# Output projection of a Mamba-2 layer: sums of squares taken four chunks at a time, with fixed leads between the engines

## The edit

The sum over the 8 tiles is made by three additions of halves in place of one reduction. The sums of four chunks are kept in `g_red`, and four small matmuls stand together in the middle of the second of these four chunks (n % 4 is 1), so that `g_red` of the following two chunks has to be there by then. Mean, root and inverse are computed for four chunks at once, and the additions to `acc` follow five chunks behind the low part. The weights of the next group are split three chunks later than the start of a group, one tile per chunk, so that the last three tiles of a group fall into its own first three chunks in VectorE's order. In the first chunk the weights' low parts come ahead of the squares.

```diff
-                for c in range(TC):
-                    n = j * TC + c
-                    dve.wait_ge(s4["hi"], at4(n))
-                    dve.tensor_tensor(g_lo[:, c % GB], chunk(n, c), ...)
-                    dve.wait_ge(s4["sq"], at4(n))
-                    dve.wait_ge(s4["sum_full"], at4(n - 2))
-                    dve.tensor_reduce(g_red[:, c % 2], g_sq[:, c % 2].rearrange("p k l -> p l k"), AX_X, ALU.add).then_inc(s4["red"], 1)
-                    if isinstance(n, int) and n == 0:
-                        for i in range(LATE, KG):
-                            weights_lo(0, 0, i)
-                    if not isinstance(n, int) or n >= 1:
-                        mean(n - 1, (c - 1) % TC)
-                    if not isinstance(n, int) or n >= 2:
-                        finish(n - 2, (c - 2) % TC)
-                    if not isinstance(j, int) or j + 1 < RG:
-                        for i in duty(j, c):
-                            weights_lo(j + 1, 1 - k, i)
+                AHEAD = 3
+                def weight_at(n):
+                    m = n - AHEAD
+                    return (m // KG + 1, m % KG) if 0 <= m < (RG - 1) * KG else None
...
+                def squares_of(n, c):
+                    q = g_sq[:, c % 2]
+                    dve.wait_ge(s4["sq"], at4(n))
+                    link(dve.tensor_tensor(q[:, 0:4], q[:, 0:4], q[:, 4:8], ALU.add))
+                    link(dve.tensor_tensor(q[:, 0:2], q[:, 0:2], q[:, 2:4], ALU.add))
+                    dve.wait_ge(s4["sum_full"], at4(n // NC - 2))
+                    dve.tensor_tensor(g_red[:, (n // NC) % 2, n % NC], q[:, 0], q[:, 1], ALU.add).then_inc(s4["red"], 1)
...
+                BEHIND = NC + 1
+                def late(m):
+                    if m % NC == 0:
+                        inverse(m // NC)
+                    finish(m)
+                for n in range(RG * TC):
...
+                    dve.wait_ge(s4["hi"], at4(n))
+                    dve.tensor_tensor(g_lo[:, c % GB], chunk(n, c), ...)
+                    if n == 0:
+                        for i in range(LATE, KG):
+                            weights_lo(0, i)
+                    if n >= BEHIND and n % NC == 1:
+                        mean(n // NC - 1)
+                    squares_of(n, c)
+                    if w:
+                        weights_lo(*w)
+                    if n >= BEHIND:
+                        late(n - BEHIND)
...
             def _(pe):
                 lend4(pe, "sum_full", "out_full")
-                pe.wait_ge(ready4, 1)
...
-                            if i == KG // 2:
-                                pe.wait_ge(s4["red"], at4(n))
-                                pe.wait_ge(s4["ms"], at4(n - 2))
-                                pe.matmul(sum_bank[:, c % 2, 0:2], g_red[:, c % 2], one_col[:], start=True, stop=True).then_inc(s4["sum_full"], 1)
+                        if i == KG // 2 and n % NC == 1:
+                            h = n // NC
+                            if h == 0:
+                                pe.wait_ge(ready4, 1)
+                            pe.wait_ge(s4["red"], at4(h * NC + NC - 1))
+                            pe.wait_ge(s4["ms"], at4(h - 2))
+                            for q in range(NC):
+                                total = pe.matmul(sum_bank[:, h % 2, 2 * q:2 * q + 2], g_red[:, h % 2, q], one_col[:], start=True, stop=True)
+                            total.then_inc(s4["sum_full"], 1)
```

More of the change, by code:

```diff
@@ L54 @@
 WARM = 28
+SQ = 32
 def mm3(pe, out, a_hi, a_lo, b_hi, b_lo, first, last):
@@ L1068, in layer_kernel @@
             g_sq = sb("g_sq", [P, 2, KG, CH])
-            g_red = sb("g_red", [P, 2, CH])
+            g_red = sb("g_red", [P, 2, NC, CH])
+            one_col = sb("one_col", [P, 2])
             o_hi = [o_hi0, sb("o_hi1", [P, KG, HID], F32R)]
             o_lo = [o_lo0, sb("o_lo1", [P, KG, HID], F32R)]
-            one_col = sb("one_col", [P, 2])
-            rms = sb("rms", [P, 4, 4])
+            rms = sb("rms", [P, 2, 4, NC])
             out_bank = pb("out_bank", [P, OB, HID])
@@ L1085, in chunk @@
                 return g_first[n] if early(n) else g_raw[:, c // NC, :, bass.ts(c % NC, CH)]
[L1087 to L1094, removed]
+            AHEAD = 3
+            MEAN, ROOT, INV, NEWTON = range(4)
+            def weight_at(n):
+                m = n - AHEAD
+                return (m // KG + 1, m % KG) if 0 <= m < (RG - 1) * KG else None
             bb = ExitStack()
@@ L1138, in _, with weights_hi @@
                 lend4(act, "hi", "sq", "root")
-                def weights_hi(j, k, i):
+                def weights_hi(j, i):
                     if i == 0:
@@ L1144, in weights_hi @@
                         act.wait_ge(o_loaded[i // HALF], (j + 1) * 16)
[L1145 to L1153, removed]
-                    for c in range(TC):
-                        n = j * TC + c
[L1156 to L1166, removed]
-                        if not isinstance(n, int) or n >= 1:
-                            root(n - 1, c - 1)
-                        if not isinstance(j, int) or j + 1 < RG:
-                            for i in duty(j, c):
-                                weights_hi(j + 1, 1 - k, i)
@@ L1173, in _, with root @@
-                groups(act, group)
-                root(RG * TC - 1, TC - 1)
+                    act.wait_ge(s4["out_full"], at4((j - 1) * TC - 1))
+                    act.activation(o_hi[j % 2][:, i], o_raw[i], ACT.Copy,
+                                   scale=nw_now[:, j % 2, i:i + 1]).then_inc(s4["o_hi"], 1)
+                def root(h):
+                    act.wait_ge(s4["ms"], at4(h))
+                    act.activation(rms[:, h % 2, ROOT], rms[:, h % 2, MEAN], ACT.Sqrt).then_inc(s4["root"], 1)
@@ new lines, in _ @@
+                for n in range(RG * TC):
+                    j, c = n // TC, n % TC
+                    if early(n):
+                        act.wait_ge(first_loaded, 32)
+                    elif c % NC == 0:
+                        act.wait_ge(g_loaded[c // NC], (j + 1) * 16)
+                    elif n == 2:
+                        act.wait_ge(g_loaded[0], 16)
+                    raw = chunk(n, c)
+                    act.wait_ge(s4["out_full"], at4(n - GB))
+                    act.activation(g_hi[:, c % GB], raw, ACT.Copy).then_inc(s4["hi"], 1)
+                    act.wait_ge(s4["red"], at4(n - 2))
+                    act.activation(g_sq[:, c % 2], raw, ACT.Square).then_inc(s4["sq"], 1)
+                    if n >= NC + 1 and n % NC == 1:
+                        root(n // NC - 1)
+                    if weight_at(n):
+                        weights_hi(*weight_at(n))
@@ L1176, in _ @@
+                root(RG * BATCH - 1)
             @block.vector
@@ L1179, in _ @@
                 dve.memset(one_col[:], 1.0).then_inc(ready4, 1)
[L1181 to L1198, removed]
+                links = [0]
@@ new lines, in link @@
+                def link(ins):
+                    links[0] += 1
+                    ins.then_inc(chain4, 1)
+                    dve.wait_ge(chain4, links[0])
+                def squares_of(n, c):
[5 more added lines that the diff above has]
+                    dve.tensor_tensor(g_red[:, (n // NC) % 2, n % NC], q[:, 0], q[:, 1], ALU.add).then_inc(s4["red"], 1)
@@ new lines, in mean, with inverse @@
+                def mean(h):
+                    r = rms[:, h % 2]
+                    dve.wait_ge(s4["sum_full"], at4(h))
+                    dve.wait_ge(s4["added"], at4((h - 2) * NC + NC - 1))
+                    sums = sum_bank[:, h % 2, 0:2 * NC].rearrange("p (c w) -> p c w", w=2)[:, :, 0]
+                    dve.tensor_scalar(r[:, MEAN], sums, 1.0 / (KG * P), RMS_EPS, ALU.mult, ALU.add).then_inc(s4["ms"], 1)
+                def inverse(h):
+                    r = rms[:, h % 2]
+                    dve.wait_ge(s4["ms"], at4(h))
+                    dve.wait_ge(s4["root"], at4(h))
+                    link(dve.reciprocal(r[:, INV], r[:, ROOT]))
+                    link(dve.tensor_tensor(r[:, NEWTON], r[:, INV], r[:, INV], ALU.mult))
+                    link(dve.scalar_tensor_tensor(r[:, NEWTON], r[:, NEWTON], -0.5, r[:, MEAN], ALU.mult, ALU.mult))
+                    dve.scalar_tensor_tensor(r[:, INV], r[:, NEWTON], 1.5, r[:, INV], ALU.add, ALU.mult).then_inc(s4["rs"], 1)
@@ L1199, in finish @@
+                def finish(n):
+                    c = n % TC
+                    dve.wait_ge(s4["rs"], at4(n // NC))
                     dve.wait_ge(s4["out_full"], at4(n))
-                    if isinstance(n, int) and n == 0:
+                    if n == 0:
                         dve.wait_ge(acc_loaded, 16)
-                    dve.scalar_tensor_tensor(acc[:, c], out_bank[:, c % OB], r[:, 2:3], acc[:, c],
+                    dve.scalar_tensor_tensor(acc[:, c], out_bank[:, n % OB], rms[:, (n // NC) % 2, INV, n % NC:n % NC + 1], acc[:, c],
@@ L1203, in finish, with weights_lo @@
```

(53 more changed lines are left out.)

## What the kernel has to compute

```python
xg = scan_out * silu(gate)                       # 1024 tokens x 8192 channels
xr = xg.reshape(b, L, G, INTER // G)             # G = 8 groups of 1024 channels
xr = xr * rsqrt(mean(xr * xr, axis=-1) + EPS)    # one factor per token and group
return (xr.reshape(b, L, INTER) * norm_weight) @ out_proj_w.T   # to 512 columns
```

## Baseline

| what | value |
|---|---|
| profiled execution, its own time | 1616.02 us |
| its span in the trace | 1614.2 us |
| granted TensorE clock, mean of the span | 0.996 |
| TensorE busy, share of the span | 99% |
| VectorE busy, share of the span | 75% |
| first matmul of the last stage | 1244.32 us |
| last addition to `acc` | starts 1611.03 us, takes 0.75 us |
| load of `g_raw` for chunks 2 and 3, issued at 1241.37 us | lands 5.7 us later |
| VectorE, `g_red`, 1024 elements | 1977 ns each |
| VectorE, `g_lo`, 1024 elements | 1218 ns each |
| VectorE, an operation on 1 element of `rms` | 159 ns each |
| VectorE, one tile of the weights' low part | 743 ns each |
| VectorE, one addition to `acc` | 751 ns each |
| weight load of TensorE, 128 columns | 188 ns each |
| weight load of TensorE, 64 columns | 137 ns each |

### Its profile

How to read it: one execution, slowest core, us unless ns; L and a number is a source line. 1 busy time by engine, 2 the same in 40 slices (tenths; PEclk the granted TensorE clock), 3 DMA queues, 4 the chain that set the end, 5 groups by cost and what they waited for, 6 DMA issues and landing times. The chain is left out here.

```text
span 1614.2 us, 28676 instructions
## 1 busy us (share of the span) xinstructions
PE 1593.4 (99%) x10460; PEld 1350.7 (84%) x10460; DVE 1206.4 (75%) x2040; ACT 1199.6 (74%) x2348; POOL 818.2 (51%) x495
## 2 busy tenths in 40 slices
PE   8999999999999999999999999999997999999999
PEld 6788888888888888888888888888886888888887
DVE  6877667676776777676776767676767899988886
ACT  4675688888888888888888888888887454444442
POOL 2253377676767677676767677776765000000000
PEclk9999999999999999999999999999999999999999
DMA  3022355555464645555464645455456633443321
GB/s 127 27 91 66 115 160 185 175 167 193 154 205 147 203 155 180 181 171 189 154 206 149 202 154 188 172 170 189 156 219 224 243 127 130 156 157 110 125 105 53
DMA packets 125899, 253.43 MB, mean 157 GB/s; under 512 B 8768, under 2 KB 44736, under 8 KB 123584
## 3 DMA queue, kind: packets, MB, share of 16 engines
q1 hardware_dynamic: 125760, 251.59, 45.4%
HBM read 212.76 MB, written 38.80 MB: 156 GB/s over the span
## 5 line engine op out<-in xcount | busy, mean ns | idle before, releaser
L59 PE MATMUL bank<-x_hi,w_hi 128*128 128x512 f32 x1152 | 462.3, 401 | 0.0
L61 PE MATMUL bank<-x_hi,w_lo 128*128 128x512 f32 x1152 | 449.6, 390 | 0.0
L60 PE MATMUL bank<-x_lo,w_hi 128*128 128x512 f32 x1152 | 448.5, 389 | 0.0
L260 DVE SCALAR_TENSOR_TENSOR hs<-bank,par,hs 128x511 f32<-128x511 f32 (+2 forms) x384 | 287.1, 748 | 176.1 <-ACT hs L252 167.1
L885 ACT ACTIVATE em<-rows,cs_tok 128x128 f32<-128x128 f32 x1024 | 312.0, 388 | 3.8 <-DMA rows<-cs_rows 3.8
L1035 POOL TENSOR_TENSOR cg<-grow,c_ch 128x768 f32<-128x768 f32 x128 | 295.7, 2335 | 3.5 <-DMA grow<-cs_grow 3.5
L157 POOL TENSOR_TENSOR w_lo<-w_raw,w_hi 128x1024 fp32r<-128x1024 f32 x73 | 223.7, 3064 | 105.5 <-ACT w_hi L153 105.4
L61 PEld LDWEIGHTS bank<-x_hi,w_lo 128*128 128x128 f32 x1152 | 216.3, 188 | 46.3
L60 PEld LDWEIGHTS bank<-x_lo,w_hi 128*128 128x128 f32 x1152 | 217.1, 188 | 40.7 <-issue 0.5
L59 PEld LDWEIGHTS bank<-x_hi,w_hi 128*128 128x128 f32 x1152 | 217.0, 188 | 40.5 <-issue 0.5
L1026 POOL TENSOR_TENSOR xw<-xd,to_end 128x384 f32<-128x384 f32 x128 | 104.1, 835 | 258.8 <-DVE xd L953 258.8
(11 more groups left out here) (167 smaller groups left out, 2729.8 us busy)
## 6 DMA issues: line engine op xcount, KB each, us to landing
rows<-cs_rows SPq DMA_DIRECT2D x128, 512.0 KB, 5.6
grow<-cs_grow SPq DMA_DIRECT2D x128, 384.0 KB, 7.1
w_raw<-w_pairs SPq DMA_DIRECT2D x73, 512.0 KB, 5.0
gated<-yg SPq DMA_DIRECT2D x128, 256.0 KB, 6.1
g_raw<-gated SPq DMA_DIRECT2D x15, 2048.0 KB, 8.1
cb<-w_out SPq DMA_DIRECT2D x16, 1024.0 KB, 7.1
cb<-x SPq DMA_DIRECT2D x4, 512.0 KB, 5.3
x_plus_ffn<-m_sb SPq DMA_DIRECT2D x8, 256.0 KB, 2.0
```

The costliest lines, as they stand in the source:

```text
L59: pe.matmul(out, a_hi, b_hi, start=first, stop=False)
L60: pe.matmul(out, a_hi, b_lo, start=False, stop=False)
L61: return pe.matmul(out, a_lo, b_hi, start=False, stop=last)
L260: dve.scalar_tensor_tensor(dst[:, back:], bank[:, 0:SEQ - back], now[:, TAPS - 1 - back:TAPS - back], dst[:, back:], ALU.mult, ALU.add).th ...
```

## A guess before measuring

The prediction took TensorE to bound the last stage, busy for all 338.0 us between 1262 and 1600 us. It added 2.1 us at the start to 1616.1 us, giving 1618.2 us, range 1614.6 to 1621.2.

## On the chip

Change in run time: +0.41%.

The changed kernel takes 1622.37 us (median of 7 runs, 1620.53 to 1624.42); the kernel before took 1615.87 us beside it. The ratio is 1.0041 with a 95% interval of 1.0031 to 1.0051: about 6.5 us slower. The execution that was profiled after the change is the longest of the seven, 1624.42 us, with a span of 1622.7 us; the one of before was 1616.02 us, with a span of 1614.2 us.

The account below looks back on a forecast made before the run.

Parts of the forecast that it names:

- the start of the last stage: At the last stage's start, TensorE waits about 2.3 us and saves some 0.25 before chunk 2: 2.1 us added.
- The wait at the first sums: At the first four sums, TensorE waits about 2.3 us for `g_red` of chunk 3, ready at about 1256.9 us.
- Four sums together save nothing: In the last stage, four sums standing together cost TensorE 0.9 us, four times the 0.22 of one sum.
- VectorE's saving buys nothing: In the last stage, VectorE's cheaper sums, about 1.4 us in place of 1.98, gain nothing by themselves.
- The tail stays the same: At the kernel's end, the tail was claimed to stay unchanged.
- The strongest rival, late weights at the handover: At seven group handovers, VectorE lags 1.3 us with the last weight tile: 3.5 us more, 1621.7 us; no own chance given.

## Afterwards

### Why the prediction was wrong

The prediction was 1618.2 us with an upper bound of 1621.2; the time is 1622.37. It named the right direction and one of the two causes. The step that failed is a term that its sum puts at nothing: the pace of the big matmuls. The one term that it has, 2.1 us for the start of the last stage, was too small as well.

**The main cause, missed.** The sum has no term for the pace of the big matmuls, as if the change left them alone. It doesn't leave their operands alone. The new order of allocation puts the weights of every second group, `o_hi1` and `o_lo1`, 32 bytes past a multiple of 64, and every matmul that streams them takes 0.233 us and not 0.227. Over the 32 chunks of 24 matmuls in these groups that is about 4.7 us of the 7.5 us by which the last stage grew. Put back alone, the place shortens the last stage by 4.7 us and brings the time to 1617.94 us, from 1.0041 to 1.0017 of the kernel before; moved alone in the kernel before, it lengthens the stage by 4.2 us and brings the time to 1620.30 us, 1.0030 of it. In the full diff this is a mere declaration that has moved, and the prediction passed over it. The Trainium skill's page SBUF — State Buffer, section Operand start alignment, asks that an operand start at a multiple of its element's size, 4 bytes here, and says of this rule that it is "about legality, not speed"; both places meet it, and they differ by 2.7% in pace.

**The wait at the first sums, right.** It was forecast from VectorE's queue at 2.3 us, with `g_red` of chunk 3 ready at about 1256.9 us. Measured: ready at 1257.2 us, in an execution that began the stage 0.6 us later, and a wait of 2.4 us. That the wait agrees to 0.1 us is in part luck. Counted from the start of the stage, VectorE was ready 0.3 us sooner than forecast, and TensorE arrived 0.5 us sooner, because fewer of its first matmuls ran at the lower clock in that execution.

**What follows from the wait, missed.** Behind it the granted clock is 0.52 for 3.4 us, close to the lower of TensorE's two levels, 1.2 GHz, where the kernel before stayed at 1.00. Some nine matmuls start up to 0.43 us apart and not 0.23, about 1.7 us more. The Trainium skill's page TensorE: Matmul & The Clock Gate, Part 1, lists two states of the clock, 1.2 and 2.4 GHz; the granted clock of 0.50 from 1244.3 to 1246.4 us and of 1.00 from 1262 to 1600 us agrees. Not all of it was lost: up to the first matmul of the second group the changed kernel needs 51.24 us and the kernel before 47.98, 3.3 us more, less than the wait and the slow matmuls together. The wait of about 0.25 us at chunk 2 is saved, and the clock rose sooner at the start of that execution: seven of its first matmuls start over 0.4 us apart, and nine before. So the term of the start, forecast at 2.1 us, measures 3.3 us. With the weights' place put back alone it is 3.3 us too. With the first sums one chunk later neither the wait nor the fall of the clock is there, yet only 1.9 us of the stage come back, because VectorE is late again at chunk 4 by 1.4 to 1.5 us.

**Four sums together save nothing, nearly right.** Four of them were forecast at 0.9 us, four times what one costs alone. Weight loads of TensorE around the third set of four sums in the changed kernel:

```profile
1304.14 0.19 PEld L62 LDWEIGHTS out_bank<-o_hi,g_lo 128*128 128x128 f32 x1
1304.37 1.09 PEld L1279 LDWEIGHTS sum_bank<-one_col,g_red 128*128 128x128 f32 x8
1305.38 0.19 PEld L60 LDWEIGHTS out_bank<-o_hi,g_hi 128*128 128x128 f32 x1
1305.49 0.19 PEld L61 LDWEIGHTS out_bank<-o_lo,g_hi 128*128 128x128 f32 x1
```

From the sums' first load to L61's load are 1.12 us, 0.23 of which is the pace of the big matmul: 0.89 us for four. Once the weights lie as before, four chunks with their sums take 0.03 us less than before, 0.5 us from the second group to the end of the stage. The Trainium skill's page TensorE: Matmul & The Clock Gate, section LDWEIGHTS (loading the stationary operand), estimates a load at its number of columns divided by 1.2, in ns; for 128 columns that is an estimate of 107 ns. The 0.11 us from one bare load to the next agrees.

**VectorE's saving buys nothing, right.** Its work from 1262 to 1600 us fell from 304.7 to 239.1 us, the three additions take 0.69, 0.42 and 0.29 us where 1.4 in all was estimated, and the stage got no shorter.

**The tail stays the same, wrong by 0.4 us.** From the start of the last big matmul to the end of the span are 3.7 us before and 4.0 to 4.1 us in all of the changed kernels. The last addition to `acc` starts later behind its matmul; why was not tried.

**The strongest rival, late weights at the handover, did not come.** It had VectorE late with the last weight tile at each of seven handovers from group to group, 3.5 us and 1621.7 us in all. TensorE waits at no group's first chunk: with the weights' place put back, each later group takes 45.4 us from its first matmul to the next group's, against 45.5 us before. That the time lies near 1621.7 us is coincidence.

### What to carry to other kernels

Before predicting a change, read the allocations in the diff like code: a small tile that moves or grows shifts every tile behind it, and with it the start of an operand that TensorE streams. Compare the starts of successive matmuls by operand, not the busy share, because a busy engine at full clock can still be 2.7% slower. And where VectorE feeds TensorE at a cold start, count the queue in order up to the first thing that TensorE asks for; moving one wait here only uncovered the next.

### What the runs showed of the hardware

- Matmuls of 512 f32r columns whose moving operand starts 32 bytes past a multiple of 64 started 0.233 us apart; on a multiple of 64, 0.227 us. It showed in the kernel before and after alike. The starts tried are 0 and 32 bytes past a multiple of 64, no others, and only `o_hi1` and `o_lo1` were moved. All the weights that went at 0.227 us lie 64 bytes past a multiple of 128, so these runs don't show that every multiple of 64 goes as well.
- After a wait of 2.4 us at the first sums TensorE's granted clock fell to a mean of 0.52 for 3.4 us, and after 2.2 us in the same place, with the weights moved back, it fell too, to 0.50 from 1257.3 to 1258.3 us. After the wait of 1.4 us at chunk 4, with the first sums one chunk later, it stayed at 1.00.
